# A decoder's self-attention as one stage, its delta rule staggered by tiles, zero-tile matmuls in TensorE's waits, one barrier a stage

## The chip, the cores and the metric

The kernel runs on 8 cores of one Trainium2 chip, each with 8 of the 64 samples; the cores don't exchange data. A core has five engines that each run a list of instructions of their own in order: TensorE (PE; its weight loads are shown as PEld), VectorE (DVE), ScalarE (ACT), GpSimd (POOL) and SyncE (SP, which here only issues DMAs). An engine passes a wait on a semaphore when another engine, or a DMA, has raised it. The metric is the device time of the slowest core in microseconds (us). TensorE's clock has two levels, 1.2 and 2.4 GHz, and the profile shows the granted share of full speed.

## The reference

```
x = ln(x + self_attention(x))             # 16 heads of 64, rotary positions, bf16 weights
x = ln(x + cross_attention(x, ctx))       # 16 heads of 8
x = ln(x + soft_mixture(x))               # 16 experts x 16 slots
x = ln(x + delta_block(x))                # below
x = ln(x + context_mlp(x, ctx))           # gelu
x = ln(x + picked_experts(x))             # 8 experts, the 16 best tokens each
...
def delta_block(x):                       # 8 heads, 64 x 64 state per head and sample
    h = silu(conv4(rms(x)));  q, k = unit(h Wq), unit(h Wk);  v = h Wv
    for each of 64 positions:
        mem = .9 mem + (h Wspike)_t;  spike = mem > .5;  mem = mem - .5 spike
        alpha = sigmoid(alpha_base + asp spike);  beta = sigmoid(beta_base + sum(spike bsp)) active
        s = s alpha;  s = s + (beta k_t) (v_t - k_t s);  y_t = q_t s
    y = x + (rms_head(y) Wo) gate
    return y + (silu(z Wff1) (z Wff3)) Wff2,  z = rms(y)
```

Here x is 64 x 64 x 128 over all cores (samples, positions, features), float32, and ln has no weights.

## The kernel before

A core holds x transposed: 128 features in the partitions, 512 columns for 8 samples of 64 positions. It goes through stages, one after the other: loads of the attention (`attn_w`), attention (`attn`), a layer norm, cross-attention, norm, the mixture (`mixin`, `route`, experts), norm, the delta block (`dpre`, the rule, `dout`), norm, the context's MLP, norm, the picked experts, norm, the store. A stage writes one program for each engine, and the code's order is the order in which an engine runs it; nothing reorders it. `Stage` (line 54) makes the buffers and semaphores. At the end of a stage's programs all engines meet at a barrier (line 65); then POOL clears the stage's semaphores (line 67) and all engines meet again (line 68).

Attention. `attn_w` loads x and the four weights, turns them on TensorE by a matmul with the identity (line 211 x, line 219 weights), splits x in three bf16 parts, and ends before the attention begins. `attn` first projects for a group of 4 heads a time (`pe_project`, line 324: three matmuls of 512 columns in a bank). DVE adds the bias and multiplies by a cosine or sine table (`dve_rope`, line 438: 32 operations of 512 elements), POOL adds the two products (line 507). Then it goes by tiles of 128 columns (2 samples): scores of 16 heads (line 346), softmax by rows on DVE (line 458 maximum, 462 subtraction, 469 sum, 473 inverse), ACT (545 exponential) and POOL (516 normalising), a turn (363), values (377), heads copied by ACT (560), and for a pair of tiles the output projection (387), added to x at line 481. Matmuls that prepare the cross-attention (`pe_cross`) stand between.

Delta rule. `dpre` makes h, the drive of the spikes and the gate; POOL prepares constants and clears buffers there (line 1520), DVE scales by columns (line 1646), and TensorE multiplies h by the spikes' weights (1558, 1566). The rule itself is solved without a loop over positions. After a scan of the spikes on DVE (lines 1433, 1437), a system of 64 unknowns for each head and sample is assembled by levels l = 0 to 5 that double the covered length: TensorE multiplies (`level`, line 1955), DVE scales (2345) and keeps two results by masks, CT (2363, 2366) and PT (2376). The 512 columns are four tiles, taken as two pairs. After level 3 a small system of each pair goes through memory to another layout (`send_systems`, line 1804), is solved on DVE (`solve_part`, lines 2400 and 2404) and comes back as blocks G and GT. From there each tile goes through couple, extend (added at line 2421), read, corrected, solve, outputs, and a projection (2019). The pair of tiles is the outer loop of the levels, of the solutions and of what follows.

`Core.warm` (line 46) multiplies a tile of zeros by itself, 128 x 512, into a bank that nothing reads. Only the picked experts use it, 15 times (`k.warm` calls from line 2824 on).

## Time and profile before

| | |
|---|---|
| time, median of 3 runs (lowest, highest) | 462.87 us (460.84, 465.31) |
| the profiled execution | 459.9 us, span of its slowest core 458.0 us |
| spans of the eight cores | 450.5 to 458.0 us |
| mean granted clock, the eight cores | .743 to .762 |
| busy in the span: PE, PEld, DVE, ACT, POOL | 321.7, 235.4, 233.7, 145.5, 119.3 us |
| DMA | 11.94 MB, 26 GB/s on average |

The profile is of the slowest core, number 3. Its page gives shares and groups of instructions; a time from the trace is microseconds from the span's start. "x" is a number of instructions. Behind a group stand its busy time with the mean of one in ns, then the idle time of the engine right ahead of it with what ended most of that ("<- ACT hT" means that ACT's writing of hT was waited for). An f32 matmul shows as two instructions, so 16 in the code are 32 in a row. A stretch by stage: loads 0 to 15.5, attention to 92.6, norm to 98.1, cross-attention to 136.0, the mixture from 141.2 to 188.6, the prelude 194.0 to 219.9, the delta rule to 376.1, its output to 395.6, the context's MLP 399.8 to 406.6, the picked experts 412.3 to 447.9.

### The profile page before, as it was taken

Reading aid. Unit: us, or ns where it says so; the run is one execution under the profiler, and the core shown is the slowest. Engines: PE = TensorE matmul, PEld = TensorE weight load, DVE = VectorE, ACT = ScalarE, POOL = GpSimd, SP = SyncE. Lnnn points to the kernel's source line nnn. Section 1 sums busy time; section 2 is a strip of 40 time slices with the busy share of each in tenths; the row PEclk is TensorE's granted clock in tenths of the full one; section 3 lists DMA queues with packets and bytes.
Section 4 is the critical chain, followed back from the end, with each engine's and each line's share of the span. In section 5 each row is a group of like instructions: output and inputs, shape, how many; then the busy total and the mean of one; then the engine's idle time right before and its main releaser. Section 6 shows DMA issues by size and latency. Waiting matters only on the chain. (4 is left out here: it accounts for less than half of the span.)

```text
span 458.0 us, 8903 instructions; the slowest of 8 cores (450.5 to 458.0 us)
## 1 busy us (share of the span) xinstructions
PE 321.7 (70%) x3523; PEld 235.4 (51%) x3523; DVE 233.7 (51%) x603; ACT 145.5 (32%) x272; POOL 119.3 (26%) x151
## 2 busy tenths in 40 slices
PE   2786766756867577637786276764799949768993
PEld 2442555523543447514544246554798837445882
DVE  2687533027512551275688899999941322214111
ACT  2210533133324367233547120000025424431332
POOL 1486511005112300092201467641332020001000
PEclk9998789575595587865989556896557876955986
DMA  5330000006000000000200000111230009200000
GB/s 115 65 61 4 3 3 1 1 5 151 2 1 0 0 1 1 0 2 0 69 2 0 1 2 1 14 18 32 38 47 3 3 0 295 75 0 1 0 1 23
DMA packets 36730, 11.94 MB, mean 26 GB/s; under 512 B 25289, under 2 KB 34705, under 8 KB 36690
## 3 DMA queue, kind: packets, MB, share of 16 engines
q1 hardware_dynamic: 32242, 10.84, 10.3%
q10 hardware_dynamic: 4448, 0.54, 0.8%
q8 instruction: 28, 0.46, 0.4%
q14 instruction: 12, 0.10, 0.1%
HBM read 10.31 MB, written 1.06 MB: 25 GB/s over the span
## 5 line engine op out<-in xcount | busy, mean ns | idle before, releaser
L1955 PE MATMUL psum<-dr_kq,dr_kSq 64*64 64x64 f32 (+1 forms) x640 | 30.3, 266 | 18.4 <-DVE dr_kq L2345 18.1
L1955 PEld LDWEIGHTS psum<-dr_kq,dr_kSq 64*64 64x64 f32 (+1 forms) x640 | 28.0, 168 | 21.2 <-issue 21.2
L130 DVE TENSOR_TENSOR X<-ln_rstd,psum 128x256 f32<-128x256 f32 x12 | 4.5, 418 | 30.8 <-ACT ln_rstd L124 30.8
L878 POOL TENSOR_TENSOR xattn_exp<-xattn_exp,xattn_row_inv 128x512 f32<-128x512 f32 x8 | 8.2, 1042 | 39.1 <-DVE xattn_row_inv L855 39.1
L2168 POOL TENSOR_TENSOR dr_kSq<-dr_kSq,dr_decay 128x256 f32<-128x256 f32 x16 | 12.4, 776 | 20.5 <-PE psum L1955 20.4
L108 PE MATMUL psum<-X,centring 128*128 128x256 f32 x24 | 10.3, 572 | 9.4 <-PEq L68 9.4
L2110 ACT ACTIVATE dr_Y<-psum 128x256 f32<-128x256 f32 x4 | 1.5, 383 | 48.3 <-PE psum L1856 48.3
L117 ACT ACTIVATE ln_sq<-psum 128x256 f32<-128x256 f32 x12 | 4.6, 384 | 33.3 <-PE psum L108 33.2
L1437 DVE SCALAR_TENSOR_TENSOR dr_spent<-dr_charge 128x32 f32<-128x32 f32 x63 | 14.0, 223 | 2.1
L1433 DVE SCALAR_TENSOR_TENSOR dr_charge<-dr_spent,dr_charge 128x32 f32<-128x32 f32 x64 | 13.7, 215 | 1.9
L516 POOL TENSOR_TENSOR attn_probs<-attn_exp,attn_row_inv 128x1024 f32<-128x1024 f32 x4 | 7.6, 1900 | 25.3 <-DVE attn_row_inv L473 25.3
L387 PE MATMUL psum<-attn_heads,attn_woT 128*128 128x256 f32 x32 | 11.4, 534 | 3.3 <-ACT attn_heads L560 3.3
L2376 DVE COPY_PREDICATED dr_PT<-level_masks,psum 128x256 f32<-128x256 uint32 x24 | 13.0, 542 | 0.0
L2182 POOL TENSOR_TENSOR dr_pairs<-dr_kSq 128x512 f32<-128x512 f32 x4 | 5.0, 1278 | 28.6 <-ACT dr_kSq L2070 28.6
L2345 DVE TENSOR_TENSOR dr_kq<-dr_kq,dr_decay 128x512 f32<-128x512 f32 x16 | 12.2, 764 | 0.0
L108 PEld LDWEIGHTS psum<-X,centring 128*128 128x128 f32 x24 | 5.9, 272 | 11.8 <-issue 10.9
L387 PEld LDWEIGHTS psum<-attn_heads,attn_woT 128*128 128x128 f32 x32 | 8.7, 279 | 5.5 <-ACT attn_heads L560 3.6
L2555 PE MATMUL psum<-dout_zT,room 128*128 128x256 f32 x32 | 10.7, 474 | 0.8 <-DVE dout_zT L2610 0.8
L481 DVE SCALAR_TENSOR_TENSOR X<-psum,attn_o_bias,X 128x256 f32<-128x256 f32 x2 | 1.0, 484 | 20.0 <-PE psum L387 20.0
L507 POOL TENSOR_TENSOR attn_q<-attn_by_cos,attn_by_sin 128x512 f32<-128x512 f32 x8 | 10.0, 1269 | 4.4 <-DVE attn_by_sin L438 4.4
L346 PE MATMUL psum<-attn_k,attn_q 32*64 32x64 f32 x512 | 7.9, 259 | 4.6 <-POOL attn_k L507 3.3
L1494 POOL TENSOR_TENSOR dpre_early<-X 128x256 f32<-128x256 f32 x2 | 1.2, 612 | 37.6 <-SPq L65 37.6
(399 smaller groups left out, 888.8 us busy)
## 6 DMA issues: line engine op xcount, KB each, us to landing
experts_w<-in_L_ffn_w_dram SPq DMA_DIRECT2D x16, 256.0 KB, 5.8
room<-in_L_attn_Wff_dram SPq DMA_DIRECT2D x3, 256.0 KB, 3.1
attn_w_x_rows<-in_x_dram SPq DMA_DIRECT2D x1, 256.0 KB, 3.8
attn_w_rows<-in_L_attn_Wq_dram SPq DMA_DIRECT2D x1, 256.0 KB, 4.2
attn_w_rows<-in_L_attn_Wk_dram SPq DMA_DIRECT2D x1, 256.0 KB, 5.2
attn_w_rows<-in_L_attn_Wv_dram SPq DMA_DIRECT2D x1, 256.0 KB, 5.3
attn_w_rows<-in_L_attn_Wo_dram SPq DMA_DIRECT2D x1, 256.0 KB, 5.4
ctx_rows<-in_ctx_dram SPq DMA_DIRECT2D x1, 256.0 KB, 4.8
```

Of the source, the lines that this page charges most:

```text
L108: nc.tensor.matmul(centre[g], k.centring[:, :], group(g), start=True, stop=True).then_inc(centred, 1)
L346: last = nc.tensor.matmul(S_BANK[side * AK:(side + 1) * AK, 2 * b + h // 2, hg, :], qk[0][g][r, hg, c, cols], qk[1][g][r, hg, c, cols], st ...
L387: last = nc.tensor.matmul(Y_BANK, w.o[:, hp, :], heads[:, hp, :, :, :], start=(hp == 0), stop=(hp == HP - 1))
L507: pool.tensor_tensor(qk[kind][g][:, hg, c, :], by_cos[kind][c][:, :], by_sin[kind][1 - c][:, :], ALU.add if c else ALU.subtract).then_inc( ...
L878: pool.tensor_tensor(rows_of(expd[c]), rows_of(expd[c]), inv[c][:, :, :].unsqueeze(3).to_broadcast([P, GH, 4, T]), ALU.mult).then_inc(prob ...
L1433: dve.scalar_tensor_tensor(charge[:, pos, :], spent[1 - u][:, :], -DECAY, charge[:, pos, :], ALU.mult, ALU.add).then_inc(charged, 1)
L1437: dve.scalar_tensor_tensor(spent[u][:, :], charge[:, pos, :], 2.0 * THRESHOLD, charge[:, pos, :], ALU.is_gt, ALU.subtract).then_inc(spent_ ...
L1955: last = nc.tensor.matmul(out[into[j], :, n, :], kS[x][r, n, keys], rhs[r, :, 1, :, :], start=True, stop=True)
L2168: pool.tensor_tensor(ks, ks, total.unsqueeze(2).to_broadcast([P, HB * (LR >> l), 1 << l]), ALU.mult).then_inc(kS_scaled[l], 1)
L2345: dve.tensor_tensor(right, right, pair[:, :, 0].unsqueeze(1).unsqueeze(3).to_broadcast([P, 2, HB * (LR >> l), L]), ALU.mult).then_inc(scal ...
L2376: dve.copy_predicated(right4(PT[x], l), mask.bitcast(U32).to_broadcast(shape), out[:, 1, :, :, :]).then_inc(pt_kept[l], 1)
L2555: nc.tensor.matmul(k.bank[2 * (n % 2) + m][:, 0:G], wt[:, at], group(zT, n // C), start=True, stop=True).then_inc(ready, 1)
```

## The change

Six things, in the diff below.

- A stage no longer clears its semaphores behind its barrier; the next stage's `block` clears them on POOL, at the front of POOL's program there, and the second barrier is gone. The semaphores of the early loads now belong to a surrounding stage.
- The two attention stages are one, `rope_attention`. Each weight has a semaphore of its own. ACT issues six small loads (biases, tables). Heads go in 4 groups, each over all 512 columns: a rotation is one DVE operation of 1024 elements from one bank with two tables (16 in place of 32), the tables are spread over the samples by POOL (four copies of 1024), POOL adds 1024 elements at a time (8 in place of 16), and the output projection is two matmuls of 512 columns for a group (8 in place of 16), summed in one bank and added to x once. Matmuls of the projections, scores, values and turns are as many as before. Each engine's order is listed item by item.
- Cross-attention has two buffers of exponentials, and ACT makes the next tile's before it copies the second half of the present turn.
- POOL's constants for the delta rule are made in the mixture's last programs, and the 14 buffers that it cleared in `dpre` are cleared by ACT at the start of the delta rule.
- In the delta rule every engine's order is written out, with tiles 0 and 1 ahead of 2 and 3. PT is copied out of its bank by ACT (`stage_pt`, 20 times) and merged by DVE later, in SBUF (`merge_pt`); SP alone sends and fetches each pair's systems, in one piece; ACT expands G, and GT of tiles 0 and 1, by copies with a mask (four for each, `expand`); a matmul (`floor_means`) takes the place of a POOL addition; a few operations on halves are joined.
- `warm` stands in all stages, 166 times in place of 15: ahead of waits and at the ends of TensorE's programs.

```diff
@@ class Stage @@
     def __exit__(self, *e):
         done = self.stack.__exit__(*e)
-        if self.own:
-            self.nc.clear_and_free_semaphores(self.own)
-            self.nc.all_engine_barrier()
+        self.k.behind += self.own
         return done
...
     def block(self):
+        if self.k.behind:
+            self.nc.clear_and_free_semaphores(self.k.behind)
+            self.k.behind = []
         return self.stack.enter_context(self.nc.Block())
@@ layer_norm, TensorE's program @@
                 nc.tensor.matmul(var[g], k.ones_mean[:, :], sq[g][:, :], start=True, stop=True).then_inc(var_ready, 1)
+            k.warm(k.bank[4], 4)
@@ rope_attention (attention_weights is gone, its loads and turnings stand here) @@
+        def pe_project(pe, p, kind, half):
+            n = 4 * p + 2 * kind + half
+            if n >= 2:
+                pe.wait_ge(multiplied, n - 1)
...
+            for part in range(3):
...
+                last = nc.tensor.matmul(k.bank[half][:, :], (w.q, w.k)[kind][:, cols], w.parts[:, part, :],
+                                        start=(part == 0), stop=(part == 2))
+            last.then_inc(projected, 1)
...
+        def pe_out(pe, p):
+            pe.wait_ge(heads_ready, p + 1)
+            for e in range(2):
+                last = nc.tensor.matmul(Y_BANK, w.o[:, 2 * p + e, :], heads[p % 2][:, e, :], start=(p == 0 and e == 0),
+                                        stop=(p == AG - 1 and e == 1))
+            last.then_inc(out_ready, 1)
+
+        def dve_rope(dve, p, kind, half):
+            dve.wait_ge(projected, 4 * p + 2 * kind + half + 1)
...
+            dve.scalar_tensor_tensor(parts[kind][half][:, :, :], k.bank[half][:, :].unsqueeze(1).to_broadcast([P, 2, N]),
+                                     w.columns[:, at:at + 1], spread[kind][:, 2 * half:2 * half + 2, :], ALU.add, ALU.mult
+                                     ).then_inc(multiplied, 1)
...
         @block.tensor
         def _(pe):
...
+            pe_turn_weights(pe, 0)
+            pe_turn_biases(pe)
+            pe_turn_weights(pe, 1)
+            pe_project(pe, 0, 0, 0)
+            pe_turn_weights(pe, 2)
+            pe_project(pe, 0, 0, 1)
+            pe_project(pe, 0, 1, 0)
+            pe_v(pe, 0)
...
         @block.scalar
         def _(act):
             act.preload_act_table_set(LOG_EXP)
+            act.dma_start(tables[0][:, :, :], k.a["rope_q"]).then_inc(tables_loaded[0], 16)
...
+            act.dma_start(tables[1][:, :, :], k.a["rope_k"]).then_inc(tables_loaded[1], 16)
@@ cross_attention @@
-        shifted, expd, probsT = ([s.sb(f"{n}{c}", [P, GH, W]) for c in range(2)] for n in ("shifted", "exp", "probsT"))
+        expd = [[s.sb(f"exp{c}_{u}", [P, GH, W]) for u in range(2)] for c in range(2)]
...
+            if c == 0:
+                k.warm(TURN_BANK, 1)
+            pe.wait_ge(probs_ready[c], t + 1)
...
             if t >= 0:
                 act_turned(act, t, 0)
-                act_turned(act, t, 1)
             if t + 1 < NT:
                 act_exp(act, t + 1, 0)
                 act_exp(act, t + 1, 1)
+            if t >= 0:
+                act_turned(act, t, 1)
@@ delta_prelude @@
-            pool.tensor_copy(w.head_ones[:, :], w.head_sum[:, :])
...
-            for m in z.CT_low + z.CT4 + z.CT5 + z.Y + z.Gb:
-                pool.memset(m[:, :, :], 0.0)
...
+                k.warm(k.bank[6], 18 if g else 5)
                 pe.wait_ge(h_ready, g + 1)
@@ delta_rule @@
-    def send_systems(eng, p, half):
+    def send_systems(eng, p):
         eng.wait_ge(compacted, 2 * p + 2)
...
+        eng.dma_start(systems_dram[p][:, :, :], compact[p][:, :, :]).then_inc(systems_out[p], 16)
+
+    def fetch_systems(eng, p):
+        eng.wait_ge(systems_out[p], 16)
+        eng.dma_start(system[p][:, :, :],
+                      systems_dram[p].rearrange("(b j) n i -> n b j i", b=NB)).then_inc(systems_in, 16)
...
+        def floor_means(x):
+            pe.wait_ge(u_kept, upto(x))
+            nc.tensor.matmul(first_bank(x)[:, :], w.head_mean[:, :], q_eps[x][:, :], start=True, stop=False)
...
-        each((couple, extend, read_v, corrected, solve, outputs), first)
-        each((couple,), second)
...
+        couple(0)
...
+        extend(0)
+        level(1, 5)
+        read_v(0)
+        couple(1)
+        level(2, 5)
+        extend(1)
+        level(3, 4)
+        corrected(0)
...
+        def stage_pt(x, l):
+            act.wait_ge(ct_kept[l], upto(x))
+            out = level_bank(x, l)[:, :].rearrange("p (w n c) -> p w n c", w=2, n=HB)
+            act.activation(staged[x][l][:, :, :], out[:, 1, :, :], ACT.Copy).then_inc(pt_kept[l], 1)
...
-            dve.copy_predicated(right4(PT[x], l), mask.bitcast(U32).to_broadcast(shape), out[:, 1, :, :, :]
-                                ).then_inc(pt_kept[l], 1)
+        def merge_pt(x, l):
...
+            dve.copy_predicated(right4(PT[x], l), mask.bitcast(U32).to_broadcast(shape),
+                                staged[x][l][:, :, :].rearrange("p n (c l) -> p n c l", l=1 << l)).then_inc(merged, 1)
```

TensorE at the start of the attention. Before, x and all four weights are turned (lines 211, 219), the stage ends (65), and the projections (324) follow:

```order
L211 MATMUL psum<-eye,attn_w_x_rows 128x128 x4
L219 MATMUL psum<-attn_w_eye,attn_w_rows 128x128 x32
L225 MATMUL psum<-attn_w_one,attn_w_qk_bias_row 128x1 x16
L65 UNCONDITIONAL_BRANCH
L569 UNCONDITIONAL_BRANCH
L324 MATMUL psum<-attn_x_parts,attn_wqT 128x512 x6
L324 MATMUL psum<-attn_x_parts,attn_wkT 128x512 x6
L662 MATMUL psum<-eye,ctx_rows 128x128 x4
L586 MATMUL psum<-attn_bv,attn_woT 128x1 x8
```

With the change:

```order
L50 MATMUL psum<-idle 128x512 x6
L372 MATMUL psum<-eye,attn_x_rows 128x128 x8
L50 MATMUL psum<-idle 128x512
L379 MATMUL psum<-attn_eye,attn_wq_rows 128x128 x8
L386 MATMUL psum<-attn_one,attn_bias_row 128x1 x25
L379 MATMUL psum<-attn_eye,attn_wk_rows 128x128 x8
L216 MATMUL psum<-attn_x_parts,attn_wqT 128x512 x3
L379 MATMUL psum<-attn_eye,attn_wv_rows 128x128 x8
L216 MATMUL psum<-attn_x_parts,attn_wqT 128x512 x3
L216 MATMUL psum<-attn_x_parts,attn_wkT 128x512 x3
L226 MATMUL psum<-attn_wvT,attn_x_parts 128x512 x3
```

Line 379 turns one weight, 216 projects, 226 makes v, 386 turns the biases, 50 is the zero tile. The first projection now stands behind the turning of Wq and Wk, and the others' turnings between the first projections.

POOL at the delta block's prelude. Before, constants (1513 to 1518) and clearings (1520) follow the squares of x (1494):

```order
L1494 TENSOR_TENSOR dpre_early<-X 128x256 x2
L1510 MEMSET dr_uT 1x512
L1513 CAST head_ones_bf<-head_sum 128x128
L1514 TENSOR_SCALAR minus_masks<-level_masks 128x192
L1515 TENSOR_SCALAR head_mean<-head_sum 128x128
L1516 MEMSET beta_cols 128x4
L1517 TENSOR_TENSOR wo<-wo,spike_cols 128x512
L1518 COPY alpha_spike<-spike_cols 128x4
L1520 MEMSET dr_CT_low 128x512 x4
L1520 MEMSET dr_CT_0 128x512
L1520 MEMSET dr_CT_1 128x512
```

With the change, from within the mixture's last stage to the end of POOL's part of the prelude:

```order
L1478 COPY alpha_spike<-spike_cols 128x4
L1483 CAST beta_cols<-spike_cols 128x4
L1487 TENSOR_TENSOR moe_left_cols<-spike_cols,beta_cols 128x4
L1483 CAST beta_cols<-moe_left_cols 128x4
L1487 TENSOR_TENSOR moe_left_cols<-moe_left_cols,beta_cols 128x4
L1483 CAST beta_cols<-moe_left_cols 128x4
L65 UNCONDITIONAL_BRANCH
L82 ISA x2
L1534 UNCONDITIONAL_BRANCH
L1541 TENSOR_TENSOR dpre_early<-X 128x256 x2
L1557 MEMSET dr_uT 1x512
L65 UNCONDITIONAL_BRANCH
```

The squares are now line 1541. The constants stand a norm earlier; the clearings are no longer on POOL.

DVE in the first levels of the delta rule. Before, scaling (2345), CT (2363) and PT (2376) of tiles 0 and 1 in turn, with the gates of the other tiles between:

```order
L2345 TENSOR_TENSOR dr_kq<-dr_kq,dr_alpha 128x512
L2363 COPY_PREDICATED dr_CT_low<-level_masks,psum 128x256
L2376 COPY_PREDICATED dr_PT<-level_masks,psum 128x256
L2272 SCALAR_TENSOR_TENSOR dr_alpha<-psum,dr_alpha 128x512
L2278 TENSOR_TENSOR dr_kq<-dr_kSq,dr_alpha 128x1024
L2345 TENSOR_TENSOR dr_kq<-dr_kq,dr_alpha 128x512
L2363 COPY_PREDICATED dr_CT_low<-level_masks,psum 128x256
L2376 COPY_PREDICATED dr_PT<-level_masks,psum 128x256
L2272 SCALAR_TENSOR_TENSOR dr_alpha<-psum,dr_alpha 128x512
L2278 TENSOR_TENSOR dr_kq<-dr_kSq,dr_alpha 128x1024
```

With the change, in the later part of the levels:

```order
L2548 TENSOR_TENSOR dr_CT_0<-psum,minus_masks 128x16x16
L2545 COPY_PREDICATED dr_CT_low<-level_masks,psum 128x64x4
L2564 TENSOR_REDUCE dr_compact<-dr_CT_low 128x8x16
L2545 COPY_PREDICATED dr_CT_low<-level_masks,psum 128x32x8
L2564 TENSOR_REDUCE dr_compact<-dr_CT_low 128x8x16
L2559 COPY_PREDICATED dr_PT<-level_masks,dr_sq 128x256
L2526 TENSOR_TENSOR dr_kq<-dr_kq,dr_decay_1 128x32x16
L2526 TENSOR_TENSOR dr_kq<-dr_kq,dr_decay_3 128x64x8
L2559 COPY_PREDICATED dr_PT<-level_masks,dr_sq 128x128x2
L2605 TENSOR_TENSOR dr_GT<-dr_GT,psum 128x16x16
L2526 TENSOR_TENSOR dr_kq<-dr_kq,dr_decay_2 128x32x16
L2548 TENSOR_TENSOR dr_CT_1<-psum,minus_masks 128x16x16
```

Line 2545 and 2548 keep CT, 2564 packs a tile's system, 2526 scales, 2605 adds GT. The merges of PT (2559) read SBUF (`dr_sq` is a slot for staged copies), stand after the levels of their tile, and share the stretch with CT of tiles 1, 2 and 3 and the end of tile 0.

## Rows read from the trace of the kernel before

**Rows 1.** The page's head and its clock line, 40 equal slices.
```profile
span 458.0 us, 8903 instructions; the slowest of 8 cores (450.5 to 458.0 us)
...
PEclk9998789575595587865989556896557876955986
```

**Rows 2.** Busy time by stretch: length, then each engine (x instructions), PEclk, DMA share, GB/s.
```profile
15.50:92.60 77.10, 57.09 (x956) 36.72 (x956) 38.11 (x51) 20.80 (x28) 32.11 (x32) 0.85 0.08 16
92.60:194.00 101.40, 70.63 (x470) 47.84 (x470) 38.37 (x87) 42.56 (x98) 16.68 (x17) 0.66 0.09 18
92.60:98.10 5.50, 3.63 (x8) 2.09 (x8) 0.75 (x2) 2.33 (x6) 0.00 (x0) 0.69 0.01 1
194.00:219.90 25.90, 13.73 (x32) 7.21 (x32) 15.21 (x26) 9.26 (x18) 14.40 (x32) 0.67 0.00 1
199.10:207.10 8.00, 0.65 (x2) 0.19 (x2) 7.89 (x5) 1.01 (x3) 8.00 (x20) 0.69 0.00 0
219.90:376.10 156.20, 113.66 (x1688) 91.68 (x1688) 116.74 (x354) 41.23 (x71) 51.47 (x58) 0.74 0.09 17
334.10:374.60 40.50, 36.22 (x672) 31.48 (x672) 10.26 (x19) 17.02 (x30) 9.08 (x8) 0.75 0.09 15
376.10:458.00 81.90, 61.39 (x325) 47.43 (x325) 20.20 (x70) 27.67 (x51) 2.75 (x5) 0.74 0.19 55
395.60:399.80 4.20, 2.23 (x8) 1.27 (x8) 0.75 (x2) 2.28 (x6) 0.00 (x0) 1.00 0.00 0
415.90:423.90 8.00, 8.00 (x27) 3.99 (x25) 4.04 (x25) 0.70 (x2) 1.04 (x1) 0.50 0.01 2
423.90:433.40 9.50, 8.95 (x82) 8.21 (x81) 1.27 (x3) 3.84 (x7) 0.00 (x0) 1.00 0.00 0
433.40:447.80 14.40, 12.38 (x91) 11.77 (x89) 2.44 (x7) 4.23 (x7) 0.00 (x0) 0.82 0.01 1
```

**Rows 3.** One line's instructions (65, 68): duration min/median/max ns, first and last start.
```profile
L65 SPq EVENT_SEMAPHORE  x18: 17/17/17, 15.0 to 457.6; - x18
...
L68 SPq EVENT_SEMAPHORE  x13: 17/17/17, 15.5 to 458.0; - x13
```

**Rows 4.** Timeline to 25 us: start, duration, engine, line, operation, idle time before.
```profile
4.79 1.08 PE L211 MATMUL psum<-eye,attn_w_x_rows 128*128 128x128 f32 x4 [4.79 <-DMA attn_w_x_rows<-in_x_dram]
...
9.39 3.59 PE L219 MATMUL psum<-attn_w_eye,attn_w_rows 128*128 128x128 bf16 x32 [3.51 <-DMA attn_w_rows<-in_L_attn_Wo_dram]
...
15.66 2.72 PE L324 MATMUL psum<-attn_x_parts,attn_wqT 128*128 128x512 bf16 x6 [2.16 <-PEq L68]
...
17.14 0.75 DVE L438 SCALAR_TENSOR_TENSOR attn_by_cos<-psum,attn_qk_bias,attn_rope_q 128x512 f32<-128x512 f32 x1 [2.32 <-PE psum L324]
...
23.33 1.46 PE L324 MATMUL psum<-attn_x_parts,attn_wqT 128*128 128x512 bf16 x6
```

**Rows 5.** Groups of the attention by line and shape, 15.5 to 92.6 us.
```profile
L387 PE MATMUL psum<-attn_heads,attn_woT 128*128 128x256 f32 x32 | 11.4, 534 | 3.3 <-ACT attn_heads L560 3.3
...
L516 POOL TENSOR_TENSOR attn_probs<-attn_exp,attn_row_inv 128x1024 f32<-128x1024 f32 x4 | 7.6, 1900 | 25.3 <-DVE attn_row_inv L473 25.3
...
L438 DVE SCALAR_TENSOR_TENSOR attn_by_cos<-psum,attn_qk_bias,attn_rope_q 128x512 f32<-128x512 f32 x8 | 6.0, 746 | 4.5 <-PE psum L324 4.5
...
L462 DVE TENSOR_TENSOR attn_shifted<-psum,attn_row_max 128x1024 f32<-128x1024 f32 x4 | 4.9, 1224 | 0.1
```

**Rows 6.** Groups of the prelude, 194.0 to 219.9 us.
```profile
L1646 DVE TENSOR_SCALAR dpre_early<-dpre_early,cols 128x256 f32<-128x256 f32 x2 | 7.8, 3914 | 0.0
L1566 PE MATMUL psum<-hT,w_spike 128*128 128x256 f32 x16 | 7.3, 622 | 0.0
...
L1558 PE MATMUL psum<-hT,w_au 128*64 128x256 f32 x4 | 1.8, 533 | 10.2 <-ACT hT L1600 10.2
```

**Rows 7.** Groups of DVE in the delta rule, 219.9 to 376.1 us.
```profile
L2376 DVE COPY_PREDICATED dr_PT<-level_masks,psum 128x256 f32<-128x256 uint32 x24 | 13.0, 542 | 0.0
...
L2421 DVE TENSOR_TENSOR dr_GT<-dr_GT,psum 128x256 f32<-128x256 f32 x4 | 1.6, 418 | 11.0 <-PE psum L1851 11.0
```

1382 lines of the change are left out of this document (812 added, 570 removed).

## The prediction

> **What bounds the kernel now.** I read the page's head first, for the span and the clock that TensorE was granted [rows 1], then a table of busy time by stretch [rows 2], then inside three stretches: the order of events in the attention [rows 4] with the prices of its operations [rows 5], the delta rule's prelude [rows 6], and the delta rule [rows 7]; last the barriers [rows 3]. The reader is to see three things. No engine is full: in 458.0 us the clock is granted in full for less than half of the slices [rows 1], and stretches between stages run at mean clocks of .66 to .74 [rows 2]. The largest stretches are the delta rule, 156.2 us with DVE 116.74 and TensorE 113.66 busy, and the attention, 77.1 us with TensorE 57.09 and DVE 38.11 busy, behind 15.5 us of loads. And each stage ends with two barriers one after the other.
>
> The sum is made against the profiled execution, 459.9 us (span 458.0 and 1.9 around it). It lies 3.0 below the median of the three runs, 462.87, and inside their spread.
>
> **Second barriers.** A first barrier lets SP go at 15.0, the second at 15.5; the last pair stands at 457.6 and 458.0 [rows 3]. So .4 to .5 us each, 13 times. Two of them belong to the attention and are counted there; 11 x .5 = **-5.5**. The clearing stays, on POOL behind the next barrier, where POOL has nothing to do at once in most stages; its cover is gone in the prelude alone, where POOL begins the stage's squares (less than .5 us). Ends: -4 and -7.
>
> **Attention.** Now: the x rows land at 4.79, the weights' turning waits for the last of four weights until 9.39, the first rotation starts at 17.14 [rows 4], and the stage ends at 92.6. After: Wq's turning waits for Wq alone, and the first projection follows it; from 4.79, 1.08 for turning x and a cold projection of 2.72 for two halves [rows 4], with the copies between, the first rotation starts at about 12. From there, DVE: 16 rotations of 1024 elements. A 512-element one takes .746, and a 1024-element sweep of PSUM 1.22 [rows 5], so 1.25 each (ends 1.2 and 1.5), 20.0; four times three sweeps of 1.22, 14.6, and about 1 for four inverses. Together 35.6. The tail after the last inverse is the normalising 1.90 [rows 5] and five steps (turn, copy, values, heads, output with its sum) of about a sweep's 1.22 and a little: 8.5, an estimate. So DVE's chain alone allows 12 + 35.6 + 8.5 = 56. TensorE: 57.09 busy at a mean clock of .85 is 48.5 at full clock [rows 2]; the turnings add 4.7 [rows 4]; the output projection, 11.4 us for 256 scattered columns a pass [rows 5], becomes half as many passes of 512 contiguous ones, which may save nothing or half of it: I take 3. That is 50 us from 4.8 on. Two chains of 50 and 56 us that feed each other do not both run without gaps: TensorE was busy for 74% of the stage before, and the listed order interleaves projections, values and the other attention's preparation, so I take 83%: 50 / .83 + 4.8 + about 2.5 for the last step and the barrier = 67.6, **-25.0**. Ends: DVE's chain with 3 us of waits, 59 (-33); the old share and the old clock, 50 / .85 / .74 + 4.8 = 84 (-8). The new ACT issues (six DMAs ahead of its copies) come before x has landed and so cost nothing; were they late, the rotations would wait for POOL's four table copies, of which each is about 1 us.
>
> **Prelude.** Two scalings of 256 elements on DVE take 7.8 us together [rows 6], where 512 elements take .746 in the attention [rows 5]; from 199.1 to 207.1, while POOL is busy without a gap with clearings, DVE finishes five operations [rows 2]. They are gone from POOL (14 as ACT copies in the delta rule, beside DVE's long scan, when ACT is busy 41 us of 156 [rows 2]). At .5 each DVE gains 6.8. TensorE waited 10.2 for hT in all [rows 6], so most of it is on the path. Eighteen zero tiles now stand in that wait. A tile has the shape of one projection matmul: six take 1.46 at full clock and 2.72 in the cold start [rows 4], so .24 to .45 each, 18 take 4.4 to 8.2, where about 3.3 of waiting is left: 1.1 to 4.9 late. If the clock stays up, the spike products (7.3 us at half clock [rows 6]) give back up to 3.4. Sum **-5**; ends -9 and -1.
>
> **Delta rule.** On DVE, 24 predicated copies of 542 ns [rows 7] become 20 from SBUF, placed later, and ACT takes the copy out of PSUM; halves joined into one operation save some 1.5 more. That alone is 3 to 5. The larger part is the end: from 334.1 to 374.6 DVE is busy 10.26 of 40.5 us, with 11.0 of waiting for TensorE ahead of one line alone, while TensorE works through the ends of all four tiles at .75 [rows 2, 7]. The written order sends the first pair's systems earlier, solves them while the second pair is in its levels, and runs tiles 0 and 1 through couple, extend, read, solve and output before. I expect the second pair's half of those 40.5 us to stay, 20, and 3 for the trip of its solution through memory, so -17; DVE's savings -4; new waits, since ACT now has 20 copies, 8 expansions and 14 clearings in the way, +2. **-19**. Ends: -29 (DVE without waits), -6 (what the stagger gains, ACT's queue or the two systems' trips through memory by one queue instead of two take back).
>
> **Zero tiles elsewhere and the other attention's order.** 151 tiles are new; 11, 27 and 23 stand in the three stretches above, 90 elsewhere. What they can return: TensorE busy 70.63 at .66 and 61.39 at .74 [rows 2]; at full clock 24.0 + 16.0 = 40.0 us less. What they cost is 90 x .24 = 22 to 90 x .45 = 41 where nothing else is waited for; most stand in waits or at a stage's end, where DVE finishes. That a small stage gains: a norm takes 5.5 us at .69 and 4.2 at 1.00 [rows 2]. I take somewhat under half of 40.0, **-17**. Ends: -30 and +4.
>
> The sum: -5.5 - 25 - 5 - 19 - 17 = -71.5, 459.9 - 71.5 = 388.4; **389 us**.
>
> **A rule against it.** The only dense stretch with a clock between the levels is 433.4 to 447.8, at .82; 423.9 to 433.4, as dense, had 1.00 [rows 2]. The Trainium skill (TensorE: Matmul & The Clock Gate, Part 1: The HAM clock gate) states that three cores of a die on dense matmuls pull the whole die to 13/16, and that zero operands do not. The trace agrees in one stretch; by that rule the attention and the delta rule would run at .81 once they are dense, and the time would be the first rival's.
>
> **Rivals.**
> *A. A denser TensorE is granted less.* The stretch at .82 speaks for it; the one before it, 8.95 of 9.5 busy at 1.00, against it [rows 2]. Price: the attention's 50 become 61 at .82, and 73 in place of 60 over .83: +13; the delta rule's 113.66 x .74 = 84 at full clock is 102 at .82, where 93 at .9 fits my 137 us: +9. 411.
> *B. The tiles keep the clock up wherever they stand.* The clock's rise at 423.9 follows a second run of tiles. Then -30 in place of -17 and -28 in place of -19: 366. Against it: tiles ran from 415.9, and the clock stayed at .50 until 423.9 [rows 2].
> *C. Slower than before: the tiles do not raise the clock, and TensorE pays for them.* Those 8.00 us at .50 with tiles in them speak for it. At a mean clock of .55 the attention takes 48.5 / .55 = 88 + 12, +7; the delta rule 84 / .55 = 153 plus 10, +7; half of 90 tiles at .45 stand on the path, +20; barriers -5.5 and prelude -2: 487. It decides from where the mean clock of the large stages falls under about .6; they have .85 and .74 without tiles.
> *D. The change doesn't do what it says: the written orders wait at places where other durations were assumed.* Each engine runs its list in order and passes such a wait on; nothing in these rows shows the durations that the order was made for. Then barriers, prelude and the attention's early start (5) remain, with a few us of the rest: about 440.
>
> **Chances.** Forecast .60, A .19, B .13, D .05, C .03. The forecast's own ends, taken as independent, come to about +-16, 373 to 405. The range 366 to 414 takes in A and B and leaves out C, D and the forecast's and A's outer ends, about 2 in 10. A measurement here tells apart about 1%, 4.6 us: faster .965 (all but C and a rest), same .01, slower .025.
>
> **What would show it.** Attention's end at 66 to 70 and a first rotation near 12; the two scalings under .5 each; DVE's waits after the last solve under 12; no second barrier; mean clocks over .8 in the stretches behind the attention. Wrong if: rotations of 1024 take over 1.5, the clock in the attention is .81 or less, TensorE is seen in tiles while its awaited operand is long there, or DVE's predicated copies stand still for ACT.

## Result and profile after

The changed kernel took 400.44, 395.25, 396.38 and 409.13 us, a median of 398.4; the kernel before on the same chip 464.1. One of the four, 409.13, fell into a disturbed execution (the cores of one die were longer at a lower clock) and is left out of the comparison; the other three have a median of 396.4, a ratio to before of 0.857 with a 95% interval of 0.848 to 0.867. (A fifth execution, 395.38, is not in these medians.) The forecast of 389 lies 7 below that, inside its range of 366 to 414.

The profiled execution took 400.4 us. Its page, the head, the clock line and the group of zero tiles:

```profile
span 398.6 us, 9060 instructions; the slowest of 8 cores (386.9 to 398.6 us)
...
PEclk9998989999999999996775577778885688898887
...
L50 PE MATMUL psum<-idle 128*128 128x512 bf16 x166 | 49.5, 414 | 3.3 <-PEq L65 1.7
```

Against [rows 1] the clock line is the first thing to read: 18 slices of 8 or 9 stand in a row at the start, where before the eighth slice was a 5 already. The low stretch that remains is the delta rule.

The table by stretch on the profiled core (core 4; columns as in [rows 2]):

```profile
0.00:66.80 66.80, 56.99 (x995) 36.40 (x1000) 38.24 (x43) 27.19 (x40) 36.20 (x34) 0.95 0.21 45
66.80:150.40 83.60, 62.40 (x528) 38.44 (x528) 39.01 (x87) 42.63 (x98) 20.42 (x28) 1.00 0.10 22
150.40:170.80 20.40, 17.50 (x59) 7.78 (x59) 8.19 (x26) 9.18 (x18) 1.70 (x3) 1.00 0.00 1
170.80:322.60 151.80, 125.40 (x1719) 92.46 (x1719) 115.33 (x348) 60.13 (x133) 38.59 (x46) 0.71 0.10 18
170.80:285.90 115.10, 89.22 (x1163) 65.01 (x1165) 99.63 (x318) 46.38 (x102) 36.54 (x44) 0.72 0.09 18
285.90:322.60 36.70, 36.18 (x564) 27.45 (x558) 15.70 (x32) 13.75 (x31) 2.05 (x2) 0.70 0.10 16
322.60:398.60 76.00, 64.16 (x357) 46.51 (x357) 20.25 (x70) 27.69 (x51) 2.65 (x5) 0.83 0.20 59
71.00:100.50 29.50, 22.49 (x266) 12.77 (x266) 17.70 (x34) 12.66 (x22) 10.18 (x10) 1.00 0.28 61
```

Set beside [rows 2], stretch by stretch, with the forecast's terms put together in the same way (a second barrier of .5 goes with each stage):

| stretch | before | after | measured | forecast |
|---|---|---|---|---|
| attention | 92.6 | 66.8 | -25.8 | -25.0 |
| between attention and prelude, and behind the rule | 101.4 + 81.9 | 83.6 + 76.0 | -23.7 | -17 - 9 x .5 = -21.5 |
| prelude | 25.9 | 20.4 | -5.5 | -5.5 |
| delta rule | 156.2 | 151.8 | -4.4 | -19.5 |
| all | 459.9 | 400.4 | -59.5 | -71.5 |

So three rows out of four come near and the delta rule missed by 15 us. The profiled core is the worst of the eight in it: the other seven took 146.2 to 150.4 us there. It is also one of two cores whose TensorE was granted .81 of full speed from about 192 us on (see the rivals), so its stretches behind that point are longer than those of the other cores. The two pieces of the rule (to the end of the second solution, and behind it) on core 7, at a clock of .82 and .85:

```profile
169.50:285.20 115.70, 82.33 (x1167) 58.73 (x1167) 100.18 (x318) 46.14 (x102) 36.83 (x44) 0.82 0.09 18
285.20:316.70 31.50, 30.96 (x558) 23.28 (x552) 16.41 (x31) 13.75 (x31) 2.22 (x2) 0.85 0.12 19
```

The piece behind the second solution was 40.5 us long before [rows 2] and is 36.7 on core 4 and 31.5 on core 7; the forecast had 23. The piece ahead of it was 114.2 and is 115.1 and 115.7; the forecast had about 112.

In that front piece DVE has less work than it had, 99.63 us for 106.2 (116.74 - 10.26 [rows 2], less .29 behind the tail), but it stands idle for 115.1 - 99.6 = 15.5 us where it stood idle for 114.2 - 106.2 = 8.0. Its waits in the whole rule (line waited with, what was waited for, total, times, longest):

```profile
DVE dr_sq L2616 <- ACT dr_kq L2261: 10.4, 4, 5.4
DVE dr_GT L2605 <- PE psum L1893: 6.1, 3, 4.1
DVE dr_kq L2526 <- PE psum L2003: 3.2, 2, 2.2
...
DVE dr_alpha L2437 <- PE psum L1933: 2.9, 1, 2.9
...
DVE dr_PT L2516 <- PE psum L1979: 1.1, 1, 1.1
DVE dr_scaled_system L2571 <- DMA dr_system<-systems_dram: 0.5, 1, 0.5
```

The first two stand behind the second solution, but for .5 us. The other four are the front piece's: 3.2 for the neighbours' products, 2.9 for the second pair's gates, 1.1 for a diagonal and .5 for the second pair's systems on their way through memory (2.3 on core 7). Before, DVE waited 1.5 us in all there, beside some 3 us at the rule's start that both have.

The merges of levels, DVE's 20 predicated copies there (the groups by form; before, 24 of 542 ns in [rows 7]):

```profile
L2559 DVE COPY_PREDICATED dr_PT<-level_masks,dr_charge 128x256 f32<-128x256 uint32 x8 | 4.6, 580 | 0.1
L2559 DVE COPY_PREDICATED dr_PT<-level_masks,dr_sq 128x256 f32<-128x256 uint32 x8 | 4.6, 577 | 0.0
...
L2559 DVE COPY_PREDICATED dr_PT<-level_masks,dr_products 128x256 f32<-128x256 uint32 x4 | 1.7, 435 | 0.1
```

Together 10.9 us for 13.0: the count fell, the price of one did not.

Where the end of the rule is lost is seen in three engines on core 7, around the end of the second solution. TensorE first (start, duration, line, operation, idle time before and what ended it): it extends tile 1 (275.20, done at 276.3), runs out of work inside the second solution and waits for one addition of DVE, the one that follows this extension.

```profile
275.20 1.12 PE L1893 MATMUL psum<-dr_GT,dr_Y 64*64 64x32 f32 x32
...
278.23 1.04 PE L50 MATMUL psum<-idle 128*128 128x512 bf16 x4
282.01 0.92 PE L1905 MATMUL psum<-dr_v,dr_GT 32*32 32x64 f32 x26 [2.74 <-DVE dr_GT L2605]
```

DVE on the same core: the addition for tile 1 (281.54) and the subtraction for tile 0 (281.87) stand behind four of the six parts of the second solution, so the addition runs 5.2 us after its operand was there. The solution ends at 284.80 + .37; the subtraction for tile 1 (286.41) comes behind it and behind three merges.

```profile
281.54 0.41 DVE L2605 TENSOR_TENSOR dr_GT<-dr_GT,psum 128x256 f32<-128x256 f32 x1
281.87 0.68 DVE L2611 TENSOR_TENSOR dr_kq<-psum,dr_v 128x512 f32<-128x512 f32 x1
...
284.80 0.37 DVE L2592 COPY dr_G_rows<-dr_Gb 128x256 f32<-128x256 f32 x1
285.10 0.42 DVE L2559 COPY_PREDICATED dr_PT<-level_masks,dr_sq 128x256 f32<-128x256 uint32 x1
...
286.41 0.72 DVE L2611 TENSOR_TENSOR dr_kq<-psum,dr_v 128x512 f32<-128x512 f32 x1
```

ACT there: the squares of tile 0's outputs and of tile 1's (L2253), and between them the expansion of the second pair's solution (L2246).

```profile
291.74 0.59 ACT L2253 ACTIVATE dr_pairs<-psum 128x512 f32<-128x512 f32 x1
...
292.48 2.44 ACT L2246 ACTIVATE dr_G<-dr_log_q,block_mask 128x128 f32<-128x128 f32 x8
...
297.76 0.59 ACT L2253 ACTIVATE dr_pairs<-psum 128x512 f32<-128x512 f32 x1
```

The squares of tiles 0 and 1 come 6.6 and 12.6 us behind the end of the second solution (285.2). The forecast had these two tiles finished by then. In matmuls: 672 stood behind it before [rows 2], and 558 to 564 do now, where half of them had been expected to go. And TensorE works through them without a gap, 30.96 of 31.5 us, a good part of it at half clock: on core 7 the clock fell to .50 at 284.1, 2.1 us after that wait of 2.74, and rose again at 294.4. A stretch at .50 begins near or behind the second solution's end on every core of this execution, 10.2 us long on four and 13.6 or 13.7 on four.

### The profile page after: what moved, and what is told of

Read it like the earlier page. It is cut to its first block and busy times, and to the rows that moved or that the text cites. A ratio compares the mean times of both kernels' runs of the same rounds, so it can differ in the third digit from the quotient of the medians.

```text
span 398.6 us, 9060 instructions; the slowest of 8 cores (386.9 to 398.6 us)
## 1 busy us (share of the span) xinstructions
PE 326.5 (82%) x3658; PEld 221.6 (56%) x3663; DVE 221.0 (55%) x574; ACT 166.8 (42%) x340; POOL 99.6 (25%) x116
## 5 line engine op out<-in xcount | busy, mean ns | idle before, releaser
L50 PE MATMUL psum<-idle 128*128 128x512 bf16 x166 | 49.5, 414 | 3.3 <-PEq L65 1.7
L1997 PEld LDWEIGHTS psum<-dr_kq,dr_kSq 64*64 64x64 f32 (+1 forms) x640 | 26.0, 163 | 14.5 <-issue 13.7
L50 PEld LDWEIGHTS psum<-idle 128*128 128x128 bf16 x166 | 15.9, 105 | 21.0 <-issue 12.0
L2345 POOL TENSOR_TENSOR dr_kSq<-dr_kSq,dr_decay 128x256 f32<-128x256 f32 x16 | 13.7, 865 | 29.4 <-PE psum L1997 29.4
L1461 DVE SCALAR_TENSOR_TENSOR dr_charge<-dr_spent,dr_charge 128x32 f32<-128x32 f32 x64 | 13.7, 214 | 1.8
L120 ACT ACTIVATE ln_sq<-psum 128x256 f32<-128x256 f32 x12 | 4.6, 384 | 22.1 <-PE psum L110 21.5
L887 POOL TENSOR_TENSOR xattn_exp<-xattn_exp,xattn_row_inv 128x512 f32<-128x512 f32 x8 | 8.2, 1044 | 19.5 <-DVE xattn_row_inv L863 19.5
L244 PEld LDWEIGHTS psum<-attn_k,attn_q 32*64 32x64 f32 x512 | 9.0, 139 | 6.7 <-issue 6.5
L292 DVE SCALAR_TENSOR_TENSOR attn_q_part<-psum,attn_bias_columns,attn_rope 128x1024 f32<-128x1024 f32 x8 | 9.9, 1279 | 1.6 <-PE psum L216 1.5
L337 POOL TENSOR_TENSOR attn_exp<-attn_exp,attn_row_inv 128x1024 f32<-128x1024 f32 x4 | 7.6, 1903 | 12.4 <-DVE attn_row_inv L328 12.4
L332 POOL TENSOR_TENSOR attn_q<-attn_q_part 128x1024 f32<-128x1024 f32 x4 | 9.4, 2360 | 4.6 <-DVE attn_q_part L292 4.6
L3225 DVE COPY topk_outs<-psum 128x128 f32<-128x128 f32 x8 | 2.3, 292 | 14.5 <-PE psum L3138 14.5
L292 DVE SCALAR_TENSOR_TENSOR attn_k_part<-psum,attn_bias_columns,attn_rope 128x1024 f32<-128x1024 f32 x8 | 9.9, 1266 | 0.0
L332 POOL TENSOR_TENSOR attn_k<-attn_k_part 128x1024 f32<-128x1024 f32 x4 | 9.4, 2355 | 0.3 <-DVE attn_k_part L292 0.3
L110 PE MATMUL psum<-X,centring 128*128 128x256 f32 x24 | 7.2, 428 | 2.6 <-PEq L65 2.6
```

Source lines behind the costliest of these rows:

```text
L50: self.nc.tensor.matmul(out, self.idle[:, :], self.idle[:, :].unsqueeze(1).to_broadcast([P, 512 // P, P]), start=True, stop=True)
L244: last = nc.tensor.matmul(S_BANK[side * AK:(side + 1) * AK, h // 2, cols], q[r, p, c, cols], key[r, p, c, cols], start=(c == 0), stop=(c = ...
L292: dve.scalar_tensor_tensor(parts[kind][half][:, :, :], k.bank[half][:, :].unsqueeze(1).to_broadcast([P, 2, N]), w.columns[:, at:at + 1], s ...
L332: pool.tensor_tensor((q, key)[kind][:, p, :, :], parts[kind][0][:, :, :], parts[kind][1][:, :, :], ALU.add).then_inc(roped, 1)
L337: pool.tensor_tensor(flat(expd[p % 2]), flat(expd[p % 2]), by_row(inv), ALU.mult).then_inc(probs_ready, 1)
L887: pool.tensor_tensor(probs, probs, inv[c][:, :, :].unsqueeze(3).to_broadcast([P, GH, 4, T]), ALU.mult).then_inc(probs_ready[c], 1)
```

## Experiments

The changes below are made on the changed kernel. A median is given beside its ratio to the kernel before, which ran on the same chip each time (its medians there: 459.2 to 461.9). Whole times within about 1% are not told apart by these intervals; there the lengths of one stage on all eight cores decide, which agree much more closely.

### The zero tiles left out

```diff
-            k.warm(k.bank[4], 4)
+            k.warm(k.bank[4], 0)
...
-            k.warm(k.bank[2], 5)
+            k.warm(k.bank[2], 0)
```

So for all 151 new tiles.

> The changed kernel without its 151 new zero tiles; the 15 of the picked experts stay, and all orders stay. Theory of the forecast (the tiles keep the clock up): 17 us slower outside the attention, the prelude and the delta rule, and 0 to 6 more inside them, so +15 to +25 us on 398, with the norms at 5.2 to 5.5 us again and the granted clock under .75 between 67 and 150 us. Rival (the stages are faster by their orders, the tiles only stand in the path): 0 to 15 us faster.

Measured: 408.05 us (405.79 to 411.85), ratio 0.888 [0.875, 0.901] for 0.857. The tiles are thus worth 12 us by the medians, 14 by the ratios. The stage that shows it best is the other attention, here on core 7 without tiles, and its prelude, and its first norm:

```profile
73.50:108.00 34.50, 23.66 (x244) 14.33 (x244) 17.82 (x34) 12.59 (x22) 10.16 (x10) 0.70 0.24 52
159.90:178.60 18.70, 13.64 (x32) 7.39 (x32) 8.19 (x26) 9.17 (x18) 1.70 (x3) 0.73 0.01 2
69.30:73.50 4.20, 2.23 (x8) 1.27 (x8) 0.75 (x2) 2.28 (x6) 0.00 (x0) 1.00 0.01 2
```

The other attention takes 34.5 at a clock of .70, and 29.5 at 1.00 with its tiles; DVE's work is the same (17.8 and 17.7), so the 5 us are the clock. Of the other seven cores six took 34.6 to 35.5 and one 31.8. The mixing of inputs took 10.1 to 11.0 for 9.6, the routing 17.6 for 17.05, and behind the rule, against a run in which no core had .81 there (the rule without tiles, below), the output stage 18.3 for 16.5, the fifth norm 5.67 for 4.20, the context's MLP 6.2 for 4.8 and the picked experts 33.4 for 31.0 (medians of the cores). The clock between 67 and 150 us was .73 to .84, where under .75 had been expected. The first four norms kept 4.20 and 1.00 without tiles, which was not expected: the attention ahead of the first ends at 1.00 by itself; why the other three kept it was not tried. And two stretches did not lose: the prelude was shorter without tiles, 18.1 to 18.7 for 20.4 to 22.1, and the delta rule was the same, 145.5 to 151.1.

### The second barriers put back

```diff
-        self.k.behind += self.own
+        if self.own:
+            self.nc.clear_and_free_semaphores(self.own)
+            self.nc.all_engine_barrier()
```

> The changed kernel with the clearing and the second barrier at each stage's end again. Theory: each costs the .4 to .5 us that it cost before, 12 to 13 of them, +5.5 to +7 us. Rival (the tiles at the ends of TensorE's programs, or a norm's start, cover it): +0 to +3.

Measured: 404.27 us (401.29 to 407.35), ratio 0.878 [0.868, 0.888], +7.9. In the trace the second barriers with their clearings take .39 to 1.08 us each, 7.3 in all on core 0. The term of the forecast was -5.5 and two more in the attention, 6.5 in all: it stands, a little small, as it had taken the price of the first and the last pair, .4 to .5, for all thirteen.

### The delta rule of before

```diff
-        send_systems(sync, 0)
-        fetch_systems(sync, 0)
+        for p in range(2):
+            send_systems(sync, p, TOP_HALF)
...
-        neighbours(0)
-        level(0, 1)
-        neighbours(1)
-        count(2)
```

And so on for the whole function; the clearings stay on ACT.

> The changed kernel with the delta rule of before (order, predicated copies out of PSUM, two queues for the systems, POOL's expansions), its buffers cleared by ACT as in the change. Theory of the forecast (the staggered order gains 19): +17 to +21 us. Theory from the changed kernel's trace (DVE is busy without a gap until 290 us in either order, then TensorE's end is worked off at 1.2 GHz, so the stagger returns little): +3 to +10. Rival (with the clock kept up ahead of it the old order is as good): -3 to +2.

Measured: 406.36 us (404.33 to 409.47), ratio 0.884 [0.875, 0.893], +10. The rule itself took 155.3 to 164.7 us, where the new one took 146.2 to 151.8: about 9 on most cores, not 17 to 21. With the old order the second solution ends 114.5 to 116.7 us behind the rule's start, about as late as with the new one (114.7 to 115.7), and the piece behind it takes 40.4 to 42.1 us on seven cores and 49.5 on one, where the new order takes 31 to 37: all that the new order returns lies behind the second solution. So the missing gain is in the rule itself and not in a stage beside it that lost as much.

### Zero tiles at the front of the rule

TensorE waits near the start of the rule, with the clock at half from about 206 to 230 us on all cores. Thirty-two tiles were put into those waits.

```diff
-        pe.wait_ge(diag_kept, NT)
         pe.wait_ge(logn_ready, NT)
+        k.warm(k.bank[7], 20)
+        pe.wait_ge(diag_kept, NT)
+        k.warm(k.bank[7], 12)
```

> The changed kernel with 32 more zero tiles in the delta rule, where TensorE waits from 204 to 213 us for the scan's end. Theory (from 206 to 230 the clock is at .50, and DVE waits 6.1 us there for TensorE's gates and neighbours, which take 3.78 and 2.0 instead of about 1.9 and 1.0): clock 1.00 in that stretch, DVE's waits there under 3, 3 to 6 us faster. Rival 1 (DVE's own work sets the time and the two waits move to other places): within 1 us. Rival 2 (the tiles run at half clock, .43 each, and outlast the wait): 3 to 6 us slower.

Measured: 393.24 us (390.71 to 396.48), -3.2, without an interval. The rule took 140.3 to 149.2. But not in the way that was expected: the clock fell all the same, from about 212 to 218 us on, for 7 to 14 us at a time where it had been 24 to 27, and DVE's two waits there, 3.2 and 2.9 us on core 0 of the change, were 2.9 each. The row of the stretch on core 0, and the two waits in its rule:

```profile
206.00:230.00 24.00, 16.79 (x178) 10.70 (x180) 18.06 (x42) 4.24 (x7) 10.43 (x13) 0.72 0.00 1
```

```profile
DVE dr_kq L2528 <- PE psum L2003: 2.9, 2, 2.2
...
DVE dr_alpha L2439 <- PE psum L1933: 2.9, 1, 2.9
```

The second solution ended 111.7 to 115.1 us behind the rule's start, for 114.7 to 115.7, 1.3 us sooner in the mean; the rest lies behind it, and is read with the table further down. That DVE's wait for L1933 stayed at 2.9 with tiles ahead of it led to the run with the gates moved: that wait is one of order, not of clock.

### The prelude without tiles

```diff
-            k.warm(k.bank[6], 4)
+            k.warm(k.bank[6], 0)
...
-                k.warm(k.bank[6], 18 if g else 5)
+                k.warm(k.bank[6], 0)
```

> The changed kernel without the 27 zero tiles of the prelude. Theory (eighteen tiles outlast a wait of about 3 us; the kernel without any new tile has a prelude of 18.1 to 18.7 us, where the change has 20.4 to 22.1): prelude under 19 us, 2 to 3.5 us faster in all. Rival (they pay by the clock behind them: the spikes' products and the delta rule's first projections at half clock): within 1 us, or slower by up to 2.

Measured: 392.83 us (388.2 to 393.52), ratio 0.847 [0.840, 0.855], -3.6. The intervals of the whole times touch, the stage does not: 18.13 to 18.15 us on all eight cores, for 22.06 on seven cores with tiles and 20.4 on one. With tiles, TensorE on the profiled core (clock 1.00):

```profile
156.69 0.65 PE L1586 MATMUL psum<-hT,w_au 128*64 128x256 f32 x2 [2.06 <-ACT hT L1628]
157.27 4.06 PE L50 MATMUL psum<-idle 128*128 128x512 bf16 x18
161.26 0.65 PE L1586 MATMUL psum<-hT,w_au 128*64 128x256 f32 x2
161.83 7.18 PE L1594 MATMUL psum<-hT,w_spike 128*128 128x256 f32 x16
```

and the stretch without tiles on the same core of this run, with its second pair of products with w_au:

```profile
152.60:170.80 18.20, 12.31 (x32) 6.74 (x32) 8.19 (x26) 9.16 (x18) 1.70 (x3) 0.81 0.00 1
```

```profile
160.69 1.11 PE L1586 MATMUL psum<-hT,w_au 128*64 128x256 f32 x2 [1.22 <-ACT hT L1628]
```

That pair starts 8.1 us into the stage without tiles, as soon as hT is there, and 10.9 us into it with them: TensorE is still in its tiles when the operand is there. Eighteen tiles take 4.06 us, and the 16 spike products behind them 7.18 at full clock, where they took 7.3 before [rows 6]. What the forecast called "7.3 us at half clock" does not depend on the clock, so there was nothing to give back.

### The rule without tiles

```diff
-        k.warm(level_bank(2, 3), 12)
+        k.warm(level_bank(2, 3), 0)
...
-        k.warm(first_bank(1), 4)
+        k.warm(first_bank(1), 0)
```

> The changed kernel without the 23 zero tiles of the delta rule. Theory (they stand where DVE is the bound and the later work takes as long without them; the kernel without any new tile needs 145.2 to 150.8 us for the rule, the change 146.2 to 151.8): within 1.5 us. Rival 1 (they hold the clock up for the last tiles' end): 3 to 6 slower. Rival 2 (they are in TensorE's path, 23 x .24): 3 to 5 faster.

Measured: 394.32 us (392.21 to 398.28), ratio 0.854 [0.846, 0.862], not told apart from the change; the rule took 146.0 to 147.1 on all cores. Its 23 tiles return nothing.

### The second gates ahead of the counts

The gates of tiles 2 and 3 (L1933) stand on TensorE behind a wait for the diagonals, which DVE writes, and behind the counts; DVE itself then waits for these gates (L2437). They need neither.

```diff
-        pe.wait_ge(diag_kept, NT)
         pe.wait_ge(logn_ready, NT)
-        each((count, beta_sums), PAIRS[0])
         project_gates(1)
+        pe.wait_ge(diag_kept, NT)
+        each((count, beta_sums), PAIRS[0])
```

> The changed kernel with one step of the delta rule moved on TensorE: the gate projections of tiles 2 and 3 stand ahead of the counts of tiles 0 and 1, in the wait for the scan's end, and not behind them. No tile added. Theory (DVE is the bound up to the second solution, so the 2.9 us that it waits for these projections come off the end): that wait under .5, 2 to 4 us faster. Rival (the time is set by TensorE's end, or the wait comes back at the neighbours): within 1 us.

Measured: 389.76 us (388.37 to 391.49), ratio 0.843 [0.839, 0.847], just clear of the change's 0.848 to 0.867: -6.6, more than expected (4.6 less than the run above, without the rule's tiles, on the same chip). The rule took 138.9 to 144.5. On the slowest core, the two pieces and DVE's longest waits:

```profile
176.60:289.10 112.50, 81.93 (x1167) 59.51 (x1167) 99.91 (x318) 46.15 (x102) 37.08 (x44) 0.83 0.10 18
289.10:320.70 31.60, 31.03 (x558) 23.34 (x554) 16.34 (x32) 13.76 (x31) 2.41 (x2) 0.85 0.12 19
```

```profile
DVE dr_GT L2605 <- PE psum L1893: 6.6, 2, 5.9
DVE dr_sq L2616 <- ACT dr_kq L2261: 6.2, 4, 2.9
DVE dr_kq L2526 <- PE psum L2003: 3.2, 2, 2.2
```

The wait at L2437 is gone, and the piece to the second solution's end is 3.2 us shorter than core 7's of the change (115.7), with the same instructions and the same DVE work (99.91 and 100.18). On all cores the second solution ended 111.2 to 112.9 us behind the rule's start, for 114.7 to 115.7. The rest of the gain lies behind it, and is the clock. On cores 0, 2, 6 and 7 it stayed at 1.00 from the second solution's end on, on core 4 it was at .50 for 3.4 us, and these are the five with the shortest rules, 138.9 to 140.6; cores 1, 3 and 5 had 10.2 to 13.7 us at .50 there and took 142.7 to 144.5. Core 0 behind the second solution, to be read against the second of the rows above:

```profile
281.70:309.00 27.30, 26.50 (x552) 20.18 (x550) 15.59 (x31) 13.88 (x31) 2.04 (x2) 1.00 0.14 22
```

The same work of TensorE takes 26.5 us for 31.0. Where the steps behind the second solution are in the order of the change, their length follows the clock. The table has the time from the second solution's end to the barrier, and how much of that time was at .50 (a stretch may begin a little ahead of it), for all cores of three runs; in the other runs 27.5 to 29.0 us were seen at 1.00 all through:

| clock behind the second solution | cores | length, us |
|---|---|---|
| 1.00 all through | this run: 0, 2, 6, 7 | 27.5 |
| 1.00, of it 2.8 or 3.0 us at .50 | tiles in front: 4; this run: 4 | 28.5 |
| 1.00, of it 3.9 to 4.1 us at .50 | tiles in front: 0, 1, 5 | 29.7 |
| 1.00, of it 6.2 or 6.3 us at .50 | the change: 1; this run: 1 | 30.8 |
| 1.00, of it 9.0 to 9.2 us at .50 | the change: 0, 7; this run: 5 | 31.6 |
| 1.00, of it 9.8 to 10.6 us at .50 | the change: 2, 3, 6; this run: 3 | 32.5 to 32.8 |
| .81 all through | tiles in front: 3, 6, 7 | 31.7 |
| .81, of it 10.2 or 10.3 us at .50 | tiles in front: 2; the change: 5 | 35.4 and 35.5 |
| .81, of it 13.7 us at .50 | the change: 4 | 36.7 |

Which of these a core gets doesn't hang on the edit alone: with the rule of the change, all eight cores had a stretch of 10.2 us or more at .50 in the profiled execution of the change, and two of eight had none in the run below with the other attention's old order. It goes with TensorE's wait for the addition for tile 1, just ahead (2.74 us on core 7 of the change). In the profiled executions of the change, of the second barriers, of the old order and of this run, TensorE had that wait for 2.0 to 2.8 us on 23 of the cores at 1.00, and on all of them the clock fell, between 1.1 us ahead of the wait's end and 2.8 us behind it; on the seven others it waited .5 to 1.3 us, and the clock did not fall there. (The change's cores 4 and 5, at .81, had no such wait; their clock fell at 302 and 304, in the midst of TensorE's work, and on one core each of two runs without prelude tiles it fell late as well, 10 and 11 us behind the second solution's end.) So cores at the same clock are to be compared. With the rule of the change and no stretch at .50 behind the second solution, the whole rule took 142.5 to 143.5 us (core 1 of the second barriers', cores 0 and 3 of the old order's); this run's four such cores took 138.9 to 140.6. Some 3 us of the gain are thus the moved step, as the theory had it, and the rest is the clock.

### The gains put together

Three kernels, each on top of the second gates ahead of the counts: with 22 tiles in front and none in the prelude; with none in the prelude; and, on top of that one, with two pairs of DVE's steps swapped.

The 22 tiles in front:

```diff
+        k.warm(k.bank[7], 10)
         project_gates(1)
         pe.wait_ge(diag_kept, NT)
+        k.warm(k.bank[7], 12)
```

DVE's steps swapped:

```diff
-        raise_logits(2)
         multiply_neighbours(0)
+        raise_logits(2)
         gates(1)
-        scale(0, 0)
         weigh(1)
+        scale(0, 0)
```

> Three things together: gate projections early, 22 zero tiles around them in the wait for the scan's end, and no zero tiles in the prelude. If their gains add: 2 to 4, 2 to 4 and 2 to 3.5, that is 387 to 391 where the change has 396 to 398. Rival (each gives the same clock or the same wait back only once): 392 to 395.

> Gate projections early, and no zero tiles in the prelude; no tiles added in the wait for the scan's end. Theory (the moved step took the wait that the added tiles were to shorten, and the tiles cost what they give): 385 to 388, the same as with those 22 tiles or up to 2 us faster. Rival (the tiles give the clock to the first levels): 389 to 392.

> The kernel of e9_gates_prelude with two swaps in DVE's order in the delta rule: the first neighbours' product of tile 0 ahead of raising tile 2's logits, and tile 1's weighing ahead of tile 0's first scaling. Theory (DVE waits 3.2 us for TensorE's neighbours while both of these could run): that wait under 1.5, 1 to 2.5 us faster than e9_gates_prelude. Rival (the wait moves to the next neighbours or to TensorE's end): within 1 us.

Measured: 386.78 us (383.46 to 392.11), ratio 0.838 [0.834, 0.842]; 388.70 (387.77 to 391.56), 0.846 [0.840, 0.851]; 387.19 (383.52 to 391.84), 0.837 [0.829, 0.844]. The three are not told apart. The prelude took 18.0 to 18.15 in all of them, the rule 140.6 to 144.7, 141.0 to 149.8 and 140.6 to 147.9. The first and the third lie clear of the change's interval: they beat both kernels, by 9 to 10 us on the change. In the third run the wait that was to go fell from 3.2 to 1.7 us, but DVE then waited 2.8 us with its next scaling, and the second solution ended no sooner (112.1 to 115.1 us behind the rule's start, 111.6 to 114.6 in the second): the rival, that the wait moves, came. Whether the gains of the prelude (3.6) and of the gates (6.6) add stays open: on the run with the gates moved the second gained only 1.1, and by the ratios nothing. Its slowest core had 20.5 us at .50 behind the second solution and took 149.8 there.

### The other attention in its old order

```diff
-        expd = [[s.sb(f"exp{c}_{u}", [P, GH, W]) for u in range(2)] for c in range(2)]
+        expd = [[s.sb(f"exp{c}", [P, GH, W])] * 2 for c in range(2)]
...
-            if t >= 0:
-                act_turned(act, t, 1)
```

> The changed kernel with the cross-attention's single exponential buffers and ACT's old order (both halves of the turn copied first, then the next tile's exponentials); its zero tiles stay. Theory (the order is worth the 1.5 us by which that stage without new tiles is shorter than before's, the tiles the rest): the stage 30 to 32 us where the change has 29.5. Rival (with the clock up, the softmax chain is what limits, and the order is worth more): 33 to 36 us.

Measured: 396.64 us (395.56 to 396.92), ratio 0.861 [0.853, 0.870], not told apart from the change in the whole. The stage took 32.0 to 33.2 us on all cores, for 29.5 on six cores of the change (31.5 and 31.6 on two): 2.5 and more for the order alone, between the theory's 1.5 and the rival's 3.5 and more. Core 6, to be read against the last row of the table after (29.5, same clock):

```profile
71.50:103.50 32.00, 22.99 (x266) 12.73 (x266) 17.58 (x34) 12.21 (x22) 10.16 (x10) 1.00 0.25 56
```

### A second solution of one column

> The changed kernel with 14 of the 15 columns of the second pair's solution left out on DVE (28 operations of about .26 us from one to the next, so 7 us of DVE's work); its result for tiles 2 and 3 is not the solution, and all that follows runs as before. Theory 1 (DVE's chain up to the end of the second solution sets the end of the delta rule): 6 to 7.5 us faster. Theory 2 (TensorE is busy without a gap from about then on with the ends of tiles 0 and 1, and tiles 2 and 3 have to wait for it): 0 to 2.5 us faster, with couple of tile 2 starting at most 2 us earlier.

```diff
-                solve_column(p, j)
+                if p == 0 or j == 0:
+                    solve_column(p, j)
```

Measured: 388.65 us (385.6 to 406.31), ratio 0.842 [0.835, 0.849], 7 us less by the ratios; the rule took 139.3 to 141.2. Core 1:

```profile
172.20:282.10 109.90, 79.09 (x1073) 55.58 (x1074) 94.12 (x289) 44.96 (x100) 36.76 (x44) 0.81 0.10 20
282.10:312.10 30.00, 29.45 (x649) 22.96 (x648) 17.10 (x32) 14.84 (x33) 2.33 (x2) 1.00 0.12 16
```

DVE has 6 us less to do ahead of the second solution's end, and that end comes at 109.2 to 111.1 for 114.7 to 115.7. Behind it TensorE is full here too, 29.45 of 30.00 us, with more left to do (649 matmuls) than in the change, and on all eight cores without a stretch at .50. So two things set the rule's end: DVE's list up to the second solution's end, some 5 us of which this run takes away, and behind it TensorE's work by its clock. The number is the first theory's, its reason only half of it: TensorE's wait for the addition for tile 1 is gone as well here, and on none of the eight cores did the clock fall. Cores at the same clock part the two. The rule of the change with 1.00 behind the second solution took 142.5 to 143.5 us, this one 139.3 to 141.2: 3 us or so are DVE's list, and the rest of what the change's cores at 1.00 took more (146.2 to 148.0) is the stretch at .50.

## Why the prediction was right, and where not

**The time is in the range, 389 for 396, because three of the four rows came near what was worked out, two of them with luck.** The delta rule did not.

**Attention, -25.0, measured -25.8.** The stage ended at 66.8 for the 67.6 forecast, by the terms named. The groups of DVE, and the first rotation:

```profile
L292 DVE SCALAR_TENSOR_TENSOR attn_q_part<-psum,attn_bias_columns,attn_rope 128x1024 f32<-128x1024 f32 x8 | 9.9, 1279 | 1.6 <-PE psum L216 1.5 <-POOL attn_q L332 0.2
...
L310 DVE TENSOR_REDUCE attn_row_max<-psum 128x16 f32<-128x1024 f32 x4 | 4.9, 1225 | 5.4 <-PE psum L244 5.4
...
L550 DVE SCALAR_TENSOR_TENSOR X<-psum,attn_bias_columns,X 128x512 f32<-128x512 f32 x1 | 0.8, 751 | 11.4 <-PE psum L278 11.4
```

```profile
9.99 2.48 DVE L292 SCALAR_TENSOR_TENSOR attn_q_part<-psum,attn_bias_columns,attn_rope 128x1024 f32<-128x1024 f32 x2 [1.02 <-PE psum L216]
```

A rotation of 1024 elements takes 1.28 (forecast 1.25). The first starts at 9.99, two us sooner than forecast, and a sweep takes 1.22; the tail is longer, since DVE's last step waits 11.4 us, where 8.5 had been estimated from the last inverse on (it was 12.1: from 54.4 to 66.5). Neither miss enters the sum, which was made from TensorE's work: 50 us at full clock, over .83 of the time from 4.8 us on. From there TensorE is busy for 54.25 of 62.0 us at a clock of .94, which is 51.0 us at full clock, and .82 of the time.

**Second barriers, -5.5 and two more.** Putting them back cost 7.9, with 7.3 us of them in the trace: 1 us more than the 6.5 of the forecast.

**Prelude, -5, measured -5.5 on the profiled core.** Right for the profiled core and by luck: the two scalings are gone, but its tiles cost 2.3 to 3.9 us (20.4 to 22.1 with them, 18.1 without), which lies inside the 1.1 to 4.9 that were worked out, and the spike products gave nothing back, since they take 7.2 us at either clock. That is one of the signs of being wrong that the prediction named: TensorE in its tiles while the operand that it waits for is there. On the seven other cores the stage gained 3.8.

**Zero tiles elsewhere and the other order, -17, measured about -19.** (The -23.7 of the table less 9 barriers.) The other attention alone went from 37.9 to 29.5, of which the tiles are 5 and the order 2.5 and more. The tiles as a whole are worth 12 to 14; the prelude's cost 3.6 and the rule's return nothing, so that the others return some 16, if these add; stage by stage, the lengths above come to 13 to 15. That the row is so near is luck in part: on the profiled core the stages behind the rule ran at .81 for most of the time and took 76.0 us, where core 1, at 1.00 for most of it, took 70.3, so without that the row would have been some 6 us beyond the measured one, an estimate. The sign of the forecast's worry was right (tiles cost where nothing else is waited for), and the place where it came true is the prelude.

**Delta rule, -19, measured -4.4 on the profiled core and -6 to -10 on the others: the step that failed.** Of its terms:
- *The tail, -17.* The sentence "I expect the second pair's half of those 40.5 us to stay, 20, and 3 for the trip of its solution through memory" is the wrong one. What stayed is 36.7 us on the profiled core and 31.5 on core 7: -3.8 and -9.0. The stagger does start the first pair's solution sooner, at 81.1 us from the rule's start for 88.3 (profiled cores). But the ends of tiles 0 and 1 need DVE too, and in the written order its steps for them stand inside the second solution and behind it (281.54, 281.87 and 286.41 on core 7), so most of the four ends' TensorE work is still done behind. That these steps are what holds it is read from the trace; no run moved them alone. I had divided the tail by tiles, where it had to be divided by what each list lets through. TensorE's work in it was 36.22 at .75 [rows 2], 27.2 at full clock, and is 26.5 now (measured at 1.00 with the gates moved): less than 1 us has left the tail. What it did gain are the gaps, 40.5 - 36.2 = 4.3 us before and .5 now, and on core 7 the clock: TensorE's 36.22 us there at .75 became 30.96 at .85. That is 3.7 and 5.3 of the 9.0 us; the profiled core, at .70, gained the gaps alone.
- *The clock in it.* With TensorE full behind the second solution its clock sets the length. 27.5 us at 1.00 became 30.8 to 32.8 on the six cores at 1.00 with a stretch at .50, and 35.5 and 36.7 on the two at .81 with one. The forecast had no term for that. On those six it goes with one wait of TensorE's, for an addition that DVE's list lets run, on core 7, 5.2 us after its operand was there.
- *DVE's savings of 4, and the new waits, +2.* The merges fell by 2.1, and DVE's work ahead of the second solution's end by 6.6. None of it reached that end, 115.1 us for 114.2, since DVE stands idle 7.5 us more, where +2 had been put. 2.9 of that is one wait in the order: the second gates stand behind the diagonals. Moved, they bring the end forward by 3 us. Another 3.2 is the wait for the neighbours, which moved on when it was shortened.

Put together for core 7, against the forecast's pieces of 114.2 - 4 + 2 = 112.2 and 40.5 - 17 = 23.5: the front 115.7, +3.5; the tail's work 27.5 at 1.00, +4.0; its clock, 31.5 for 27.5, +4.0. These are 11.5 us; the whole rule missed its 136.7 (156.2 - 19.5) by 10.5 there (147.2), since the 1.5 us behind the tail in the stretch of before are gone, of which the forecast had taken off .5 for the barrier.

**The rivals.** *A, a denser TensorE is granted less,* was partly seen: on the profiled core the output stage behind the rule ran at .81 and took 18.4 us, on cores 0 and 1 at 1.00 and 16.5; the rule had .71 there, and .83 and .81 on those two; and it is 12 us longer than core 1 in all (398.6 and 386.9). It came by pairs of cores, 4 and 5 from about 192 us on, while 6 and 7 were granted 1.00 until 332. The Trainium skill (TensorE: Matmul & The Clock Gate, Part 1: The HAM clock gate) states this level as 13/16, for the whole die; the trace of before agrees, with all four cores of either die at .81 from 433.4 to 434.1 us on, and the trace after agrees with the level, and not with the die. It is not settled what sets it off: of the twelve experiments only the one with 32 tiles in front (four cores) and the one with the short solution (two cores) show that level at all, though TensorE has as much to do in the others. The attention was not granted less (.94 to 1.00 on all cores), so A's 411 did not come. *B, the tiles keep the clock up wherever they stand,* fell: in the rule 23 of them returned nothing, and with 32 more the clock fell later and for a shorter time, but it fell. *C* fell: the clocks of attention and rule, .95 and .71 on the profiled core, lie above its .6. *D* holds where the order makes an engine wait: the second gates, and the addition for tile 1.

## What to carry to other kernels

When an order is staggered so that half of a tail should move forward, list for that half every step on every engine and where it stands in each list: a tail moves only as far as its last dependent step, and here that step stood on DVE, inside and behind the very solution that the half was to be clear of. A stretch that is full of TensorE work pays for a clock that falls at its start (3 to 5 us on 27 here), and one short step that stands late in another engine's list can be what goes ahead of the fall (here an addition of .4 us, for which TensorE waited up to 2.8 us); zero tiles help where such a stage of short matmuls waits on others (the other attention, from 34.5 to 29.5), and cost their own time where the matmuls behind them do not get faster with the clock. An engine that has less to do but ends no earlier has new waits: look for the one whose producer stands behind a wait that it doesn't need.

## What the runs showed of the hardware

- The 16 spike products (128x256, f32) take 7.2 to 7.3 us whether TensorE's granted clock is .50 (7.3 before, at .50 for the first 5.3 us of it) or 1.00 (7.18 after). Their moving operand hT is read with its columns 64 apart; that this is the reason was not tried.
- A zero tile took .23 us at full clock (18 in 4.06), and .32 in the mean where the clock fell among them (18 in 5.74 on core 5).
- A predicated copy from SBUF took 435 to 580 ns, about what one from PSUM took (542).
- The level of .81 was granted to pairs of cores of a die with the change, and not in every execution: in the run with 32 tiles in front it was cores 2, 3, 6 and 7 that had .81 from 176 to 179 us on, while 0, 1, 4 and 5 had 1.00.
- On 30 cores at 1.00 in four runs, the clock fell to .50 around the second solution's end on the 23 whose TensorE waited 2.0 to 2.8 us there for one addition, and on none of the seven whose wait for it was .5 to 1.3 us. That the wait is the cause was tried only in so far as the run with the short solution, without that wait, had no such fall on any core.
- In the rule the clock was at .50 for about 24 to 27 us, from 202 to 208 on, on every core of the changed kernel; with 32 tiles ahead of it for 7 to 14 us, from 212 to 218 on.
